# A chain of four transformer blocks on one core: local attention's GpSimd clears the next stage's tiles at its head, and the closing stage of test-time training folds an identity matrix into its last weights

## The chip, the core and the metric

One core of a Trainium2 chip runs the whole program. The metric is device microseconds (us) of one launch; the median of a few runs counts, and the profile comes from one execution of its own.

## What is computed

The input is x, 8 sequences of 1024 tokens with 256 channels, all in float32. Four blocks follow one another, each with a residual and a layer norm (no learned gain) around it:

```
x = LN(x + attention(x))                      # 16 heads of 16 channels, full 1024x1024 softmax
x = LN(x + ffn(x))                            # ffn: two layers, each of
      h = shift(x); q,k,v = h @ wqkv          #   windowed local attention, 8 heads of 64,
      q,k = l2norm, scale, rotary             #   a query window of 128 sees 2 windows of keys
      x = x + softmax(q k^T + mask) v @ wo
      x = x + (a * gelu(g)) @ w2 + b2         #   gated FFN on a layer-normed, shifted x
x = LN(x + ttt(x))                            # test-time training: a scan over 64 mini-batches of 16
x = LN(x + x @ W^T + b + (x @ V_r) @ C^T)     # a linear layer with a low-rank correction
```

The last line is where half of the change lies. The correction is folded ahead of the chunks into one 256x256 matrix, W^T + V_r C^T, which the kernel keeps as `w[3]`.

## The kernel before, in words

**Stages.** The program is a row of ten stages, each a function that allocates tiles and semaphores and returns a Job: attn_project (tile names pj), attn_core (co), attn_close (cl), window_attn (wa0), gated_ffn (gf0), window_attn (wa1), gated_ffn (gf1), ttt_project (tp), ttt_scan (ts), ttt_close (tc). `model` runs them one after the other with a barrier between. SBUF is used from two sides in turn: stage n+1 is built on the side of stage n-1, so it may load its constants while stage n runs, once the last stores of stage n-1 have landed. For that each Job has `finish` (wait for one's own last stores), `clear` (memsets on GpSimd, each of which counts up the semaphore `set_`), `constants` (loads on SyncE's DMA queue, some of which wait for `set_`) and `first` (first data loads).

**The order on an engine** is written by `pipelined(eng, n, steps)`: for each step s it issues the listed functions in the order of the list, each for tile s - lag. Every engine executes its own list in order; whatever stands behind a waiting instruction waits too. This holds for SyncE, which issues all DMAs.

**window_attn** (`run` from line 986) goes over 64 tiles of 128 tokens. TensorE's list is at line 1128: the transposes of the shifted input (`turn_x`, L1047), the product with v's weights (`project_v`, L1066), scores (L1088), products for q and k (L1057), output projection (L1125), transposes of the probabilities (L1102), `times_v` (L1114) and the transposes of the rotated q and k (`turn_unit`, L1074). SyncE's list: `load` (the two halves xf and xs of a tile, L953 and L954; for tile 1 it instead calls `before.finish` and `after.begin`, which issues all constants of the next gated_ffn), `load_mask` (L1020), `load_rest` (L1014), `prepare_next`, `store`. In gated_ffn's constants (from L1404) eight loads (L1405 to L1412) are followed by a wait for the two memsets of its `clear` (L1394 and L1395: the tiles zero and power), then two loads of w2 (L1414, L1415) and, in gf0 only, a store of zeros (L1417). GpSimd's list: `norm_p(1)` (L1223), `lengths` for k and q (the power, L1206, and the product, L1211), `norm_p(0)`, and `clear_next`, which for tile 1, at the end of step 1, waits for `before.finish` and does the next stage's memsets.

**ttt_close** (from line 2491) goes over 16 chunks of 512 tokens, each 4 rows of 128 by 256. A chunk passes five normalisations, i = 0 to 4, and three products with 256x256 weights, i = 1 to 3. For normalisation i VectorE runs `measure(i)`: for i > 1 it first adds the product's PSUM and a bias or residual into r[i] (L2778, two instructions), then statistics (L2784), aggregation (L2788) and the variance plus epsilon (L2790, 128x4 or 128x8). GpSimd's `root(i)` raises that to -0.5 (L2708), VectorE's `offset(i)` makes -mean*rstd (L2799, two SBUF operands), and ScalarE's `apply(i)` normalises (L2679). TensorE transposes (`turn`, L2642), ScalarE copies (L2688), and TensorE multiplies (`product`, L2654). GpSimd besides makes `scaled` (`gained`, L2715), r[1] (`joined`, L2722), xb = x + bias (`residual`, L2728) and yb = n[3] + bias (`residual_last`, L2734), each 4 instructions of 128x256 per chunk. The lags of the five normalisations are 0, 1, 3, 5 and 7, so 16 - 7 = 9 steps hold all five. The lists of VectorE and GpSimd:

```
[(measure, 0), (measure, 4), (offset, 0), (measure, 3), (offset, 4), (measure, 2), (offset, 3),
 (measure, 1), (offset, 2), (offset, 1)]
[(gained, 1), (root(0), 0), (root(4), NORM_LAG[4]), (joined, 1), (residual_last, NORM_LAG[4] - 1),
 (root(3), NORM_LAG[3]), (residual, NORM_LAG[3] - 1), (root(2), NORM_LAG[2]), (root(1), NORM_LAG[1])]
```

Below, a step of ttt_close is counted from one `measure(0)` to the next on VectorE. `measure(4)` waits for yb and for product 3, `apply(3)` waits until yb has been read off n[3]. Ahead of the chunks VectorE adds the low-rank product from PSUM into w[3] (L2757) and raises `bias_done` to 4, for which TensorE and GpSimd wait.

Of the kernel before, what the change touches and what calls it, by code (L numbers as in the profile page):

```python
# [11 lines left out]
ALU = mybir.AluOpType  # L12
# [3 lines left out]
P = 128  # L16
B, L, D = 8, 1024, 256
NT = B * L // P
# [858 lines left out]
def window_attn(nc, side, name, src, dst, wqkv, wo, q_scale, k_scale, rope, masks, masks0, ident):  # L877
# [108 lines left out]
    def run(before, after):  # L986
# [209 lines left out]
        def _(pool):  # L1196
# [29 lines left out]

            def clear_next(t, k, p):
                if isinstance(t, int) and t == 1:
                    before.finish(pool)
                    after.clear(pool)  # L1230

            pipelined(pool, NT, [(norm_p(1), 2), (lengths(1), 0), (lengths(0), 0), (norm_p(0), 1), (clear_next, 0)])

# [1257 lines left out]
def ttt_close(nc, side, z1, xq, xs, gain_row, post_w_col, post_b_col, wo, ln_w_col, ln_b_col, up_w, up_b_row,  # L2491
# [21 lines left out]
    xb = st.sb("xb", [P, TPC, D])  # L2513
    yb = st.sb("yb", [P, TPC, D])
    scaled = st.sb("scaled", [P, TPC, D])
# [17 lines left out]
    xb_done = st.sem("xb_done")  # L2533
    yb_done = st.sem("yb_done")
    turned = [None] + [st.sem(f"turned{i}") for i in (1, 2, 3)]
# [35 lines left out]
    def run(before, after):  # L2571
# [39 lines left out]
        def _(pe):  # L2611
# [10 lines left out]
            for c in range(DC):  # L2622
                pe.matmul(y_ps[3][c][:, 0], vt[:, c * P:(c + 1) * P], ct[:], start=True, stop=True).then_inc(bias_mm, 1)  # L2623
            pe.wait_ge(bias_done, 4)

# [36 lines left out]
        def _(act):  # L2662
# [3 lines left out]
            def apply(i):  # L2666
                def fn(t, k, p):
                    act.wait_ge(nb_done[i], t + 2)
                    if i == 0:
                        act.wait_ge(scaled_done, t * 4 + 4)  # L2670
                    elif i == 4:
                        act.wait_ge(stored[p], k * 64 + 64)
                    else:
                        act.wait_ge(turned[i], t * DC + DC)
                    if i == 3:
                        act.wait_ge(yb_done, t * 4 + 4)
                    src, dst = (z_in_sb[p] if i == 0 else r[i]), (out[p] if i == 4 else n[i])
                    for g in range(G[i]):
                        act.activation(groups(dst, i)[:, g], groups(src, i)[:, g], ACT.Identity,  # L2679
                                       bias=nb[i][:, g:g + 1], scale=rstd[i][:, g:g + 1]).then_inc(normed[i], 1)  # L2680
                return fn
# [13 lines left out]
        def _(pool):  # L2695
            pool.sem_inc(scaled_done, 4)
            pool.sem_inc(xb_done, 8)
            pool.sem_inc(yb_done, 4)
            for p in range(2):
# [29 lines left out]

            def residual_last(t, k, p):  # L2730
                pool.wait_ge(normed[3], t * G[3] + 3 * G[3])
                pool.wait_ge(summed[4], t * 2 + 4)
                for a in range(TPC):
                    pool.tensor_tensor(yb[:, a], n[3][:, a], bias[2][:], ALU.add).then_inc(yb_done, 1)  # L2734

            pipelined(pool, NC, [(gained, 1), (root(0), 0), (root(4), NORM_LAG[4]), (joined, 1), (residual_last, NORM_LAG[4] - 1),
                                 (root(3), NORM_LAG[3]), (residual, NORM_LAG[3] - 1), (root(2), NORM_LAG[2]),
# [3 lines left out]
        def _(ve):  # L2741
# [16 lines left out]
            ve.wait_ge(bias_done, 4)  # L2758
            wide_bias = bias[0][:].rearrange("r (a c) -> r a c", a=1).to_broadcast([P, 2, D])

            def measure(i):

                def fn(t, k, p):
# [5 lines left out]
                    if i == 3:  # L2769
                        ve.wait_ge(xb_done, t * 4 + 12)  # L2770
                    if i == 4:
                        ve.wait_ge(yb_done, t * 4 + 8)
                    if i > 1:
                        for j in range(2):
                            part = slice(2 * j, 2 * j + 2)
                            ve.wait_ge(y_mm[i - 1], t * 2 + j + 3)
                            b = (wide_bias, xb[:, part], yb[:, part])[i - 2]
                            ve.tensor_tensor(r[i][:, part], y_ps[i - 1][j][:], b, ALU.add).then_inc(summed[i], 1)  # L2778
# [158 lines left out]
```

## Time and profile before

| what | us |
|---|---|
| three runs, median (lowest to highest) | 5874.53 (5865.55 to 5879.39) |
| the profiled execution, its own time | 5866.69 |
| its span in the trace | 5864.8 |
| window_attn wa0, from the start of its first product to gf0's | about 1838 to 2787 |
| window_attn wa1 | about 3298 to 4248 |
| ttt_close | about 5512 to the end, 5865 |

The profile gives each engine's instructions with start and duration, the idle time before them and what released it. PE is TensorE's matmul side and PEld its weight loads, DVE VectorE, ACT ScalarE, POOL GpSimd, and SPq the DMA queue of SyncE. L1414 is line 1414 of the kernel. A row of the timeline may merge several instructions of one kind; "x8" says how many.

### The profile page before, as it was taken

The numbers are of one execution on the slowest core, as the hardware profiler recorded it, in microseconds if no ns is written. First come the engines' busy times: TensorE is split into PE (matmuls) and PEld (weight loads), VectorE is DVE, ScalarE is ACT, GpSimd is POOL, SyncE is SP. The second block draws the span as 40 slices with busy tenths as digits, with TensorE's granted clock in tenths as the row PEclk, the third lists the DMA queues.
The fourth block names the chain that finished last, engine by engine and source line by source line (L and its number), as shares of the span: only waits on it lengthen the run. The fifth ranks groups of instructions, "written<-read, shape, count | busy, mean of one in ns | idle before, by whom it ended". The sixth has DMA issues, their size and how long they took to land. (4 is left out here: it accounts for less than half of the span.)

```text
span 5864.8 us, 122136 instructions
## 1 busy us (share of the span) xinstructions
PE 5543.9 (95%) x34096; PEld 3142.2 (54%) x34096; DVE 3877.8 (66%) x9466; ACT 3170.2 (54%) x7351; POOL 2024.8 (35%) x2383
## 2 busy tenths in 40 slices
PE   9899999999987999999999899999999999888687
PEld 5222332223224666666555466666655556666566
DVE  7888888888846666666233466666634444488687
ACT  2277777777753666666111266666611122277576
POOL 2000000000014666666111266666522200066686
PEclk9799999999998999999999999999999999999888
DMA  7666655566534000101211101000122137655332
GB/s 221 141 82 84 85 81 77 81 86 84 80 88 152 30 29 29 32 29 32 82 54 46 39 29 31 30 29 29 38 86 72 61 109 239 223 184 172 120 106 77
DMA packets 510993, 495.21 MB, mean 84 GB/s; under 512 B 110784, under 2 KB 415264, under 8 KB 510880
## 3 DMA queue, kind: packets, MB, share of 16 engines
q1 hardware_dynamic: 510880, 493.87, 35.3%
q8 instruction: 51, 0.84, 0.1%
q14 instruction: 62, 0.51, 0.0%
HBM read 323.98 MB, written 168.39 MB: 84 GB/s over the span
## 5 line engine op out<-in xcount | busy, mean ns | idle before, releaser
L581 DVE TENSOR_REDUCE co_neg_max<-co_row_ps 128x1 f32<-128x1024 f32 x1024 | 1215.9, 1217 | 189.6 <-PE co_row_ps L466 187.8
L541 ACT ACTIVATE co_probs<-co_col_ps 128x512 f32<-128x512 f32 x2048 | 1117.8, 598 | 361.3 <-PE co_col_ps L483 334.8
L483 PE MATMUL co_col_ps<-co_q,co_k 99*128 99x512 bf16 x2048 | 706.4, 382 | 9.4 <-ACT co_probs L541 6.6
L1223 POOL TENSOR_TENSOR wa_probs<-wa_probs,wa_recip 128x512 f32<-128x512 f32 x512 | 521.4, 1039 | 459.9 <-DVE wa_recip L1269 459.9
L466 PE MATMUL co_row_ps<-co_k,co_q 96*128 96x512 bf16 x2048 | 632.3, 391 | 13.2 <-DVE co_idb L575 6.4
L1257 DVE CUSTOM_DVE_ANT_0 wa_sim<-wa_s_ps,wa_mask 128x256 f32<-128x256 f32 x1024 | 375.8, 414 | 397.1 <-PE wa_s_ps L1088 363.3
L1149 ACT ACTIVATE wa_probs<-wa_sim,wa_low 128x256 f32<-128x256 f32 x1024 | 510.3, 500 | 194.9 <-DVE wa_low L1257 194.9
L494 PE MATMUL co_o_ps<-co_probs,co_v 128*32 128x512 f32 x4096 | 545.5, 605 | 3.4 <-ACT co_probs L541 1.8
L483 PEld LDWEIGHTS co_col_ps<-co_q,co_k 99*128 99x128 bf16 x2048 | 195.3, 96 | 656.3 <-ACT co_probs L541 481.2
L565 POOL COPY co_v<-co_dense 128x512 f32<-128x512 f32 x32 | 19.6, 614 | 1428.7 <-DMA co_dense<-values 1428.7
L1660 DVE SCALAR_TENSOR_TENSOR gf_hg<-gf_a_ps,gf_bias,gf_ge 128x512 f32<-128x512 f32 x160 | 120.2, 751 | 580.7 <-PE gf_a_ps L1512 580.7
L1547 ACT ACTIVATE gf_ge<-gf_g_ps,gf_bias 128x512 f32<-128x512 f32 x160 | 109.9, 687 | 714.3 <-PE gf_g_ps L1512 714.3
L1057 PE MATMUL wa_qk_ps<-wa_w,wa_hT 128*128 128x512 f32 x1024 | 478.9, 611 | 1.0 <-ACT wa_hT L1138 1.0
L1206 POOL TENSOR_TENSOR wa_inv<-wa_ssq,wa_power 128x8 f32<-128x8 f32 x256 | 418.9, 1636 | 156.0 <-DVE wa_ssq L1296 142.4
L1169 ACT COPY wa_pT<-wa_p_ps 128x512 f32<-128x512 f32 x512 | 274.8, 589 | 321.9 <-PE wa_p_ps L1102 321.9
L466 PEld LDWEIGHTS co_row_ps<-co_k,co_q 96*128 96x128 bf16 x2048 | 197.5, 99 | 220.1 <-DVE co_neg_max L581 54.7
L1057 PEld LDWEIGHTS wa_qk_ps<-wa_w,wa_hT 128*128 128x128 f32 x1024 | 186.2, 192 | 230.9 <-issue 229.1
L1512 PE MATMUL gf_g_ps<-gf_hT,gf_wg 128*128 128x512 f32 x640 | 307.6, 603 | 1.8 <-ACT gf_hT L1560 1.8
L1211 POOL TENSOR_TENSOR wa_unit<-wa_turned,wa_inv 128x512 f32<-128x512 f32 x256 | 266.9, 1043 | 110.7 <-POOL wa_inv L1206 109.3
L1512 PE MATMUL gf_a_ps<-gf_hT,gf_wg 128*128 128x512 f32 x640 | 302.9, 596 | 0.0
L1530 PE MATMUL gf_y_ps<-gf_v,gf_hg 128*128 128x256 f32 x1280 | 293.4, 384 | 8.2 <-DVE gf_hg L1669 8.2
L1088 PE MATMUL wa_s_ps<-wa_kT,wa_qT 64*128 64x256 f32 x2048 | 292.3, 404 | 0.5 <-ACT wa_qT L1188 0.5
(239 smaller groups left out, 10049.8 us busy)
## 6 DMA issues: line engine op xcount, KB each, us to landing
co_q<-qk_parts SPq DMA_DIRECT2D x384, 128.0 KB, 8.5
co_k<-qk_parts SPq DMA_DIRECT2D x384, 128.0 KB, 11.2
ts_rc<-rec SPq DMA_DIRECT2D x63, 641.0 KB, 4.2
qk_parts<-pj_split SPq DMA_DIRECT2D x48, 512.0 KB, 4.2
rec<-tp_recs SPq DMA_DIRECT2D x16, 1028.0 KB, 5.5
wa_xr<-x SPq DMA_DIRECT2D x128, 128.0 KB, 2.0
x<-wa_out SPq DMA_DIRECT2D x128, 128.0 KB, 1.9
gf_x<-x SPq DMA_DIRECT2D x64, 256.0 KB, 3.4
```

The costliest lines, as they stand in the source:

```text
L466: mm = pe.matmul(row_ps[u % 2][:, half], q1[p][0:ROWS, h, qt * P:(qt + 1) * P], k1[p][0:ROWS, h, half * CH:(half + 1) * CH], start=True, s ...
L483: pe.matmul(col_ps[pos % 3][:], k2[p][0:K2, h, kt * P:(kt + 1) * P], q2[p][0:K2, h, qc * CH:(qc + 1) * CH], start=True, stop=True).then_in ...
L494: mm = pe.matmul(o_ps[32 * h:32 * h + 32, :], v[p][:, kt, h], probs[m % 4][:, h], start=(kt == 0), stop=(kt == KT - 1))
L541: act.activation(probs[m % 4][:, h], col_ps[place(m, h) % 3][:], ACT.Exp, scale=float(EA) ** -0.5).then_inc(col_read, 1)
L581: ve.tensor_reduce(neg_max[p][:, u:u + 1], row_ps[u % 2][:].rearrange("r a n -> r (a n)"), AXX, ALU.max, negate=True).then_inc(maxed, 1)
L1057: mm = pe.matmul(qk_ps[i][:], hT[p][:, c], w[:, c, i * INNER:(i + 1) * INNER], start=(c == 0), stop=(c == DC - 1))
L1149: act.activation(probs[p][:, h], sim[:, h], ACT.Exp, bias=low[:, h:h + 1], scale=-1.0, accum_out=total[:, h:h + 1]).then_inc(exped, 1)
L1206: pool.tensor_tensor(inv[:, i], ssq[:, i], power[:], ALU.pow).then_inc(inv_done[i], 1)
L1223: pool.tensor_tensor(part, part, recip[:, 2 * g:2 * g + 2].rearrange("r (h e) -> r h e", e=1).to_broadcast([P, 2, 2 * WIN]), ALU.mult).the ...
L1257: ve.tensor_tensor_reduce(out=sim[:, h], in0=s_ps[j][:, g % 2], in1=mask[p][:], scale=-1.0, scalar=3e38, op0=ALU.add, op1=ALU.min, accum_o ...
L1512: mm = pe.matmul(bank[:], wg[:, c, lo:lo + P], hT[p][:, c], start=(c == 0), stop=(c == DC - 1))
L1530: pe.matmul(y_ps[j][:, a], hg[:, m, lo:lo + P], v[:, m], start=(m == 0), stop=False)
```

## The change

In window_attn, GpSimd's `before.finish` and `after.clear` stand ahead of its list, not in a step at the end of tile 1. In ttt_close, the tile yb, its semaphore and `residual_last` are gone; VectorE adds the 128x128 identity onto the two diagonal blocks of w[3] ahead of the chunks, the product then gives n[3] + n[3] @ w[3], and `measure(4)` adds the bias row itself, broadcast over two rows of 128. TensorE waits for `bias_done` 6 in place of 4.

```
-            def clear_next(t, k, p):
-                if isinstance(t, int) and t == 1:
-                    before.finish(pool)
-                    after.clear(pool)
-
-            pipelined(pool, NT, [(norm_p(1), 2), (lengths(1), 0), (lengths(0), 0), (norm_p(0), 1), (clear_next, 0)])
+            before.finish(pool)
+            after.clear(pool)
+            pipelined(pool, NT, [(norm_p(1), 2), (lengths(1), 0), (lengths(0), 0), (norm_p(0), 1)])
...
-    yb = st.sb("yb", [P, TPC, D])
...
-            pe.wait_ge(bias_done, 4)
+            pe.wait_ge(bias_done, 6)
...
-                    if i == 3:
-                        act.wait_ge(yb_done, t * 4 + 4)
...
-            def residual_last(t, k, p):
-                pool.wait_ge(normed[3], t * G[3] + 3 * G[3])
-                pool.wait_ge(summed[4], t * 2 + 4)
-                for a in range(TPC):
-                    pool.tensor_tensor(yb[:, a], n[3][:, a], bias[2][:], ALU.add).then_inc(yb_done, 1)
-
-            pipelined(pool, NC, [(gained, 1), (root(0), 0), (root(4), NORM_LAG[4]), (joined, 1), (residual_last, NORM_LAG[4] - 1),
+            pipelined(pool, NC, [(gained, 1), (root(0), 0), (root(4), NORM_LAG[4]), (joined, 1), 
                                  (root(3), NORM_LAG[3]), (residual, NORM_LAG[3] - 1), (root(2), NORM_LAG[2]),
                                  (root(1), NORM_LAG[1])])
...
             ve.wait_ge(bias_done, 4)
-            wide_bias = bias[0][:].rearrange("r (a c) -> r a c", a=1).to_broadcast([P, 2, D])
+            for c in range(DC):
+                own = slice(c * P, (c + 1) * P)
+                ve.tensor_tensor(w[3][:, c, own], w[3][:, c, own], idf[:], ALU.add).then_inc(bias_done, 1)
+            wide_bias, last_bias = (bias[i][:].rearrange("r (a c) -> r a c", a=1).to_broadcast([P, 2, D]) for i in (0, 2))
...
-                    if i == 4:
-                        ve.wait_ge(yb_done, t * 4 + 8)
...
-                            b = (wide_bias, xb[:, part], yb[:, part])[i - 2]
+                            b = (wide_bias, xb[:, part], last_bias)[i - 2]
```

## Rows read from the trace of the kernel before

**Rows 1.** The page: busy time of each engine, its share, instructions.
```profile
PE 5543.9 (95%) x34096; PEld 3142.2 (54%) x34096; DVE 3877.8 (66%) x9466; ACT 3170.2 (54%) x7351; POOL 2024.8 (35%) x2383
```

**Rows 2.** The timeline, start of wa0: start us, us, engine, line, instruction [idle before].
```profile
1842.46 0.49 SPq L1412 DMA_DIRECT2D gf_idf<-ident  x1
...
1844.45 1.64 POOL L1206 TENSOR_TENSOR wa_inv<-wa_ssq,wa_power 128x8 f32<-128x8 f32 x1 [11.82 <-DVE wa_ssq L1296]
...
1865.06 1.11 PE L1074 MATMUL wa_qk_ps<-wa_idf,wa_unit 128*128 128x128 f32 x4 [2.46 <-POOL wa_unit L1211]
...
1867.30 0.38 SPq L1414 DMA_DIRECT2D gf_v<-w  x1
...
1869.12 0.43 SPq L954 DMA_DIRECT2D wa_xs<-x  x1
...
1872.91 0.48 PE L1047 MATMUL wa_ty_ps<-wa_idf,wa_xf 128*128 128x128 f32 x1 [6.74 <-DMA wa_xs<-x]
```

**Rows 3.** The timeline, the same place of wa1, TensorE alone.
```profile
3325.70 1.12 PE L1074 MATMUL wa_qk_ps<-wa_idf,wa_unit 128*128 128x128 f32 x4 [2.46 <-POOL wa_unit L1211]
3333.29 0.48 PE L1047 MATMUL wa_ty_ps<-wa_idf,wa_xf 128*128 128x128 f32 x1 [6.47 <-DMA wa_xs<-x]
```

**Rows 4.** Busy time by window inside wa0: window, length, PE, PEld, DVE, ACT, POOL, PEclk.
```profile
2000.00:2200.00 200.00, 200.00 (x1313) 133.73 (x1312) 137.73 (x420) 131.45 (x364) 130.82 (x113) 1.00 0.10 30
```

**Rows 5.** The timeline, TensorE's product with v's weights, tiles 0 and 1 of wa0.
```profile
1873.39 3.42 PE L1066 MATMUL wa_vo_ps<-wa_w,wa_hT 128*128 128x512 f32 x4
...
1888.56 1.98 PE L1066 MATMUL wa_vo_ps<-wa_w,wa_hT 128*128 128x512 f32 x4
```

**Rows 6.** Groups of instructions, ttt_close: count | busy us, mean ns | idle before.
```profile
L2734 POOL TENSOR_TENSOR tc_yb<-tc_n,tc_bias 128x256 f32<-128x256 f32 x64 | 44.6, 726 | 0.0
...
L2757 DVE TENSOR_TENSOR tc_w<-tc_y,tc_w 128x256 f32<-128x256 f32 x2 | 0.7, 416 | 0.0
```

**Rows 7.** The timeline of GpSimd, one full step of ttt_close.
```profile
5670.36 1.01 POOL L2708 TENSOR_TENSOR tc_rstd<-tc_var,tc_power 128x4 f32<-128x4 f32 x1 [1.84 <-DVE tc_var L2790]
...
5676.83 1.01 POOL L2708 TENSOR_TENSOR tc_rstd<-tc_var,tc_power 128x4 f32<-128x4 f32 x1
...
5680.56 1.99 POOL L2708 TENSOR_TENSOR tc_rstd<-tc_var,tc_power 128x4 f32<-128x4 f32 x2
```

**Rows 8.** The timeline of VectorE, the same step, up to the next measure(0).
```profile
5664.08 1.64 DVE L2784 BATCH_NORM_STATS2 tc_stats<-tc_z 128x6 f32<-128x128 f32 x8
...
5674.06 0.77 DVE L2799 SCALAR_TENSOR_TENSOR tc_nb<-tc_mv,tc_rstd 128x4 f32<-128x4 f32 x1
...
5677.89 0.68 DVE L2790 TENSOR_SCALAR tc_var<-tc_mv 128x4 f32<-128x4 f32 x1
...
5681.12 0.17 DVE L2790 TENSOR_SCALAR tc_var<-tc_mv 128x4 f32<-128x4 f32 x1
...
5682.72 0.54 DVE L2799 SCALAR_TENSOR_TENSOR tc_nb<-tc_mv,tc_rstd 128x4 f32<-128x4 f32 x1 [0.82 <-POOL tc_rstd L2708]
5683.19 1.63 DVE L2784 BATCH_NORM_STATS2 tc_stats<-tc_z 128x6 f32<-128x128 f32 x8
```

**Rows 9.** The timeline of VectorE, the steps before and after yb begins, and draining.
```profile
5573.61 1.63 DVE L2784 BATCH_NORM_STATS2 tc_stats<-tc_z 128x6 f32<-128x128 f32 x8
...
5589.55 1.63 DVE L2784 BATCH_NORM_STATS2 tc_stats<-tc_z 128x6 f32<-128x128 f32 x8
...
5601.10 2.04 DVE L2790 TENSOR_SCALAR tc_var<-tc_mv 128x4 f32<-128x4 f32 x1
...
5606.97 1.63 DVE L2784 BATCH_NORM_STATS2 tc_stats<-tc_z 128x6 f32<-128x128 f32 x8
...
5803.37 0.65 DVE L2790 TENSOR_SCALAR tc_var<-tc_mv 128x4 f32<-128x4 f32 x1
```

**Rows 10.** The timeline of TensorE in ttt_close: three products, then a wait.
```profile
5672.27 12.13 PE L2654 MATMUL tc_y<-tc_w,tc_xT 128*128 128x256 f32 x48
...
5687.14 1.09 PE L2642 MATMUL tc_turn<-tc_idf,tc_n 128*128 128x128 f32 x8 [1.86 <-ACT tc_xT L2688]
```

More of the change, by code:

```diff
@@ L2533, in ttt_close @@
     xb_done = st.sem("xb_done")
-    yb_done = st.sem("yb_done")
     turned = [None] + [st.sem(f"turned{i}") for i in (1, 2, 3)]
@@ L2697, in _ @@
             pool.sem_inc(xb_done, 8)
-            pool.sem_inc(yb_done, 4)
             for p in range(2):
```

## The prediction

> **What bounds the kernel now.** I read the page first. TensorE is busy for 95% of the span [rows 1], so a change elsewhere pays only where TensorE stands still. Then I read the two places that the change touches: the start of each window_attn, in the timeline and in the waits, and ttt_close, engine by engine.
>
> Start of wa0 [rows 2]: SyncE issues the last of eight constant loads at 1842.46 and nothing more until 1867.30, when the load of w2 goes out. It stood at the wait for GpSimd's memsets, which stand at the end of GpSimd's step for tile 1. The 24.3 us (1867.30 less 1842.95) cost nothing by themselves, but behind that wait stand the loads of tile 2. Its half xs is issued at 1869.12, TensorE ends its last transposes at 1866.17 (1865.06 and 1.11) and stands still for 6.74 us until that load lands. wa1 shows the same with 6.47 us [rows 3]. Further on, TensorE is busy for 200.00 of 200 us at a granted clock of 1.00 [rows 4], so a delay at the start is not made up later: it moves the stage's end.
>
> ttt_close is the one stage that TensorE doesn't bind. One step takes 5683.19 less 5664.08 = 19.11 us on VectorE [rows 8]. GpSimd begins root(4) at 5670.36 and has no gap up to the end of root(1), 5680.56 and 1.99 = 5682.55 [rows 7]. That looks like a GpSimd bound. But VectorE is nearly as full: its variance for root(1) is ready only at 5681.29 (5681.12 and 0.17) [rows 8], while the pair root(2), root(1) ends at 5682.55, so root(1), half of 1.99 us, began about 5681.56. It could begin at most 0.27 us earlier. Both engines bind at once.
>
> **Part 1, the clears first.** Removed: nothing. Moved: the wait for the previous stage's stores and two memsets, to the head of GpSimd's list. What is queued behind that wait is GpSimd's first power, which starts at 1844.45 after 11.82 us without work [rows 2]; SyncE makes the same wait and is already past it and past eight loads at 1842.46. So the wait has ended before GpSimd is needed, cost 0. On SyncE's queue two w2 loads, in wa0 a store of zeros, and the loads of tile 2 follow at about 1843; even with the 3.8 us that xs took from issue to use (1869.12 to 1872.91) it is there by 1850, 16 us early. The mask and xr of the next tiles wait for VectorE's scores and come within the step. What is late next? Nothing external: the transposes of tile 2 follow those at 1866.17. Gain 6.74 + 6.47 = 13.2 us.
>
> The clock adds a little. The four products after the pause take 3.42 us, the same ones a tile later 1.98 [rows 5]: 1.7 times as long, so mostly at the lower of the two levels, 1.2 against 2.4 GHz. The engine is cold already at 1865.06 (four transposes in 1.11 us), so without the pause some of the cold stretch lies behind it. The bounds are 0 and 1.44 us a stage; I take 0.5, as most of that stretch has still to be worked through. Part 1: 13.2 + 1.0 = **14.2 us**.
>
> **Part 2, no yb.** Removed: 64 GpSimd instructions of 726 ns, 44.6 us [rows 6], 2.90 us a chunk, and two waits. TensorE's products keep their number and shape. The bias row read by VectorE in yb's place costs the same, as the other operand is PSUM; I put it at 0. Added ahead of the chunks: two VectorE adds of 128x128. The trace doesn't show them; the nearest row is the 128x256 add at 416 ns [rows 6]. Bounds 0 and 0.83 us, I take 0.6, all on the path to the first measure(0). TensorE's wait for 6 is covered by that same work.
>
> A full step, replayed from measure(0) as zero with today's durations. GpSimd: root(4) at 6.3, joined 7.3 to 10.0, then root(3) at once to 11.2 (today 12.8 to 13.8 [rows 7]), residual 11.2 to 14.0. VectorE: offset(4) stood at 10.0 for 0.77 us (at 5674.06) [rows 8], held up by GpSimd's first yb add; it now meets only a root. I give it 0.2, gain 0.56. measure(2) then ends in its variance at 13.2 (today 13.8 (5677.89) [rows 8]), which still meets residual and ends with it at 14.0; offset(3) stands behind residual instead of inside it, gain 0.45. measure(1) keeps its 2.1 us, root(1) cannot start before it, gain 0.1. Sum 1.1 us, step 18.0. Against the full 2.90 us this is little, because VectorE takes over as the bound. The bounds of a step's gain: 0.1 (nothing but root(1)) and 1.6. The upper one is TensorE's loop: the three products take 12.13 us from 5672.27 and end at 5684.40; the chain of turns and copies that follows [rows 10] leaves about 5.4 us more, 17.5 in all. Nine such steps: 9.9 us.
>
> The trace holds a trial of its own [rows 9]. The step from 5573.61 has no yb and takes 15.94 us, the next one has yb but no measure(4) and takes 17.42, of which one variance at 5601.10 took 2.04 us instead of the 0.17 of an undisturbed one [rows 8]. I take 1.4 us for it. In draining, a variance takes 0.65 us under yb [rows 9], 0.48 too much; four steps, 1.9 us. The step between, number 16, gets 0.8 (offset(4) and half of offset(3)). Part 2: 9.9 + 1.4 + 1.9 + 0.8 - 0.6 = **13.4 us**.
>
> Those stretches are the place for a rule. The rows show that small VectorE instructions wait for GpSimd's adds: 0.77, 0.68 and once 2.04 us [rows 8, 9]. The Trainium skill, SBUF — State Buffer, "SBUF: two separate sides", says that VectorE in a two-port mode, or with two SBUF inputs, and GpSimd share a pair of ports by an exclusive lock, held by whichever starts first for its whole instruction. By that rule a blocked instruction would lose at most one add of 726 ns, and the 2.04 us row disagrees: it outlasted almost three. By the rule the sum stays, and the slower rival below would be nearly impossible; by the row it keeps a small chance.
>
> **The sum.** 14.2 + 13.4 = 27.6 us. The profiled execution took 5866.7 (its span 5864.8 and 1.9 around it), so it would be 5839.1. The median of the runs is 5874.5, 7.8 above it; against that I forecast **5847 us**.
>
> **The rivals.**
> - *ttt_close gains nothing*: VectorE is the bound already, and the freed port time goes to other collisions, as residual now falls on measure(2). For it speaks the 0.27 us above, against it the step of 15.94. Part 1 alone: 5874.5 - 14.2 + 0.6 = 5861. Chance 0.14.
> - *The start gains nothing*: another transfer or wait stands behind the one removed (the mask, which waits for VectorE's scores, or xs behind the bigger w2 load). Against it: 16 us of room. Part 2 alone: 5861. Chance 0.05.
> - *GpSimd was the only bound*: all 44.6 us come off. Against it: VectorE waits only 0.82 us before its last offset. 5874.5 - 14.2 - 44.6 + 0.6 = 5816. Chance 0.03.
> - *Slower: VectorE starved by GpSimd in every step.* With the phases moved, three small instructions a step (variances 3 and 2, the last offset) are locked out through a whole run of adds, at 2.04 us each where I have 0.4 (an estimate, between 0.17 and 0.68), 0.72 and 0.54: 4.4 us, a step of 22.4. That is 3.3 over today, 9 x 3.3 = 30 us lost against 16.3 won elsewhere (14.2 + 1.9 + 0.8 - 0.6): 5888. It decides from a step of 20.9. For it speaks one row [rows 9]; chance 0.03.
> - *The change doesn't do what it says* (SyncE still waits, as `finish` comes late): the time stays 5874 less part 2; counted with the second rival.
>
> My forecast, with part 2 between 7 and 19 us, has the remaining 0.75.
>
> **How the numbers follow.** Within the forecast the ends are 5874.5 - 13.2 - 7 = 5854 and 5874.5 - 16.1 - 19 = 5839. Two rivals at 5861 hold 0.19, and the runs of before spread by 14 us, 7 to either side, which a median only halves. The range is 5832 to 5863. About 0.2%, 11.7 us, is what a measurement of this kernel can tell from no change. Part 1 or part 2 alone, at 13 to 14 us, lies just past it, so I give a third of those 0.19 and a little of the forecast to no change: faster 0.84, same 0.12, slower 0.04.
>
> **What would show it.** In wa0 and wa1: the w2 load issued right after the identity's, at about 1843; no wait for xs before the transposes of tile 2; gf0's first product some 7 us nearer to wa0's. In ttt_close: no yb; steps of 18.0 us; root(3) right behind joined; VectorE's wait before the last offset 1.1 to 1.2 us in every step, though GpSimd is free; the first measure(0) 0.6 us later against the stage's start. It would be wrong if TensorE stood at another load in tile 2, if the step stayed at 19, or fell below 17.5.

## The result, and the profile after

The changed kernel takes **5833.08 us** (median of 6 runs, 5829.90 to 5835.26), the kernel before, run beside it, 5870.89 us (median of 6 runs, 5865.55 to 5879.73). The ratio is 0.9933 with a 95% interval of 0.9921 to 0.9945: faster by 37.8 us, where 27.6 had been forecast. The profiled executions stand at 5866.69 us before and 5835.26 us after, only 31.4 us apart: that of before is 4.2 us below its median, that of after 2.2 us above its own. This difference between pair and medians turned out to be the interesting part.

The page, busy times of the engines. Against [rows 1], GpSimd has lost 41.7 us and 64 instructions, and VectorE has two more:

```profile
PE 5533.8 (95%) x34096; PEld 3134.0 (54%) x34096; DVE 3870.0 (66%) x9468; ACT 3169.2 (54%) x7351; POOL 1983.1 (34%) x2319
```

**The start of wa0**, timeline (start us, us, engine, line, instruction, idle before); beside [rows 2]. From here on the lines of the later functions are lower by 3, those of ttt_close by 5 to 14:

```profile
1840.13 0.30 POOL L1391 MEMSET gf_zero<- 8x256 f32 x1 [6.19 <-DMA x<-cl_out]
...
1843.65 0.49 SPq L1409 DMA_DIRECT2D gf_idf<-ident  x1
1844.19 0.45 SPq L1411 DMA_DIRECT2D gf_v<-w  x1
...
1845.92 1.64 POOL L1206 TENSOR_TENSOR wa_inv<-wa_ssq,wa_power 128x8 f32<-128x8 f32 x1 [5.45 <-DVE wa_ssq L1293]
1846.07 0.45 SPq L954 DMA_DIRECT2D wa_xs<-x  x1
...
1866.62 1.12 PE L1074 MATMUL wa_qk_ps<-wa_idf,wa_unit 128*128 128x128 f32 x4 [2.46 <-POOL wa_unit L1211]
...
1867.53 0.42 PE L1047 MATMUL wa_ty_ps<-wa_idf,wa_xf 128*128 128x128 f32 x1
```

GpSimd's memset runs at 1840.13, released by the last store of the stage before, and GpSimd still waits 5.45 us for VectorE afterwards: the moved wait costs it nothing. The w2 load follows the identity's at once, xs is issued at 1846.07 and not 24 us later, and TensorE goes into the transposes of tile 2 without idle time. From wa0's first product to gf0's first product it was 949.4 us and is 942.8 (1839.31 to 2782.10); for wa1, 950.1 and 943.6. Together 13.2 us, as much as the two pauses. One pair of profiles is coarse for this: in the profiles of kernels with the same code there, such a stretch differs by 1.4 to 2.8 us. Over all 13 profiles wa0's is 950.10 us on average in the four kernels with the old start and 942.46 in the nine with a new one, wa1's 950.02 and 942.88: 14.8 us together.

**A full step of ttt_close**, timelines of GpSimd and then of VectorE; beside [rows 7, 8]:

```profile
5672.25 2.77 POOL L2714 TENSOR_TENSOR tc_r<-tc_scaled,tc_q 128x256 f32<-128x256 f32 x4
5675.22 1.02 POOL L2700 TENSOR_TENSOR tc_rstd<-tc_var,tc_power 128x4 f32<-128x4 f32 x1 [0.19 <-DVE tc_var L2777]
5676.21 2.78 POOL L2720 TENSOR_TENSOR tc_xb<-tc_x,tc_bias 128x256 f32<-128x256 f32 x4
5678.95 1.01 POOL L2700 TENSOR_TENSOR tc_rstd<-tc_var,tc_power 128x4 f32<-128x4 f32 x1
5681.14 1.01 POOL L2700 TENSOR_TENSOR tc_rstd<-tc_var,tc_power 128x4 f32<-128x4 f32 x1 [1.17 <-DVE tc_var L2777]
```

```profile
5682.32 0.54 DVE L2786 SCALAR_TENSOR_TENSOR tc_nb<-tc_mv,tc_rstd 128x4 f32<-128x4 f32 x1 [1.12 <-POOL tc_rstd L2700]
5682.93 1.64 DVE L2771 BATCH_NORM_STATS2 tc_stats<-tc_z 128x6 f32<-128x128 f32 x8
...
5692.49 0.42 DVE L2777 TENSOR_SCALAR tc_var<-tc_mv 128x4 f32<-128x4 f32 x1
5700.25 0.54 DVE L2786 SCALAR_TENSOR_TENSOR tc_nb<-tc_mv,tc_rstd 128x4 f32<-128x4 f32 x1 [1.12 <-POOL tc_rstd L2700]
5700.72 1.44 DVE L2771 BATCH_NORM_STATS2 tc_stats<-tc_z 128x6 f32<-128x128 f32 x7
```

A step is 5700.72 less 5682.93 = 17.8 us, against 19.1. Now GpSimd waits for VectorE before root(3) (0.19) and root(1) (1.17), and VectorE waits for GpSimd only before its last offset: 1.12 us for root(1), and then 0.54 us in an instruction that takes 0.16 alone. From the first `tc_w` instruction to the end the stage took 353.2 us (5511.63 to 5864.8) and takes 333.4 (5499.90 to 5833.3): 19.8 us less, where 13.4 had been forecast.

### The profile page after: what moved, and what is told of

Its sections match the earlier page's. It is cut to its first block and busy times, and to the rows that moved or that the text cites. A ratio compares the mean times of both kernels' runs of the same rounds, so it can differ in the third digit from the quotient of the medians.

```text
span 5833.3 us, 122033 instructions
## 1 busy us (share of the span) xinstructions
PE 5533.8 (95%) x34096; PEld 3134.0 (54%) x34096; DVE 3870.0 (66%) x9468; ACT 3169.2 (54%) x7351; POOL 1983.1 (34%) x2319
## 5 line engine op out<-in xcount | busy, mean ns | idle before, releaser
L466 PE MATMUL co_row_ps<-co_k,co_q 96*128 96x512 bf16 x2048 | 632.6, 391 | 13.3 <-DVE co_idb L575 6.3
## 6 DMA issues: line engine op xcount, KB each, us to landing
co_k<-qk_parts SPq DMA_DIRECT2D x384, 128.0 KB, 11.9
```

The costliest lines, as they stand in the source:

```text
L466: mm = pe.matmul(row_ps[u % 2][:, half], q1[p][0:ROWS, h, qt * P:(qt + 1) * P], k1[p][0:ROWS, h, half * CH:(half + 1) * CH], start=True, s ...
```

## The experiments

Medians are given with the lowest and highest run, and ratios with their 95% interval, always against the kernel before run in the same batch: 5870.42 us (5867.03 to 5875.68) in the first, 5869.52 (5861.86 to 5879.2) in the second, 5872.44 (5864.53 to 5882.08) in the third. "Stage" is ttt_close as measured above.

The theory after the result: the start gives 13.2, a step of ttt_close 1.3, and the 6 us that the pair of profiles doesn't show are stretches in which VectorE is locked out for much longer than one add, which the profile of before has once and the median run more often. The rivals: the rest comes from other stages or is chance; and what is gained in ttt_close comes from the wait for yb, not from GpSimd's time.

### 1. The kernel before once more

No edit.

> The kernel before, unchanged, profiled once more. The six runs of it so far lie in two clumps, 5865 to 5867 us and 5874 to 5880 us, and its profile came from the lower one, where one offset of VectorE took 2.60 us and one variance 2.04 us behind GpSimd's adds. Theory: the clumps are how often a small VectorE instruction is locked out like that in ttt_close; if this profile is of the upper clump, its ttt_close (353.2 us in the first profile) is longer by 8 to 12 us and shows several such instructions. Rival: the clumps come from elsewhere, and ttt_close is 353 us in either. Ratio to before 1.000, within 0.002.

Measured: 5870.65 us (5866.83 to 5873.56, 10 runs), ratio 0.9998 (0.9989 to 1.0007). Its ttt_close took 356.1 us, and three of its steps 21.2 us instead of 19.1. Here is the end of one of them, GpSimd and then VectorE:

```profile
5685.63 2.79 POOL L2715 TENSOR_TENSOR tc_scaled<-tc_n,tc_gain 128x256 f32<-128x256 f32 x4
```

```profile
5684.89 0.16 DVE L2799 SCALAR_TENSOR_TENSOR tc_nb<-tc_mv,tc_rstd 128x4 f32<-128x4 f32 x1 [0.46 <-POOL tc_rstd L2708]
5685.86 2.58 DVE L2799 SCALAR_TENSOR_TENSOR tc_nb<-tc_mv,tc_rstd 128x4 f32<-128x4 f32 x1 [0.82 <-POOL tc_rstd L2708]
5688.37 1.63 DVE L2784 BATCH_NORM_STATS2 tc_stats<-tc_z 128x6 f32<-128x128 f32 x8
```

And the end of the next one, which is not held up (timeline of both engines):

```profile
5706.00 0.16 DVE L2799 SCALAR_TENSOR_TENSOR tc_nb<-tc_mv,tc_rstd 128x4 f32<-128x4 f32 x1 [1.12 <-POOL tc_rstd L2708]
...
5706.76 2.79 POOL L2715 TENSOR_TENSOR tc_scaled<-tc_n,tc_gain 128x256 f32<-128x256 f32 x4
5706.98 0.55 DVE L2799 SCALAR_TENSOR_TENSOR tc_nb<-tc_mv,tc_rstd 128x4 f32<-128x4 f32 x1 [0.82 <-POOL tc_rstd L2708]
5707.59 1.64 DVE L2784 BATCH_NORM_STATS2 tc_stats<-tc_z 128x6 f32<-128x128 f32 x8
```

Both times the last offset starts 0.22 to 0.24 us behind the first of GpSimd's four adds. Once it ends with the first add (5706.98 and 0.55 = 5707.53), once with the fourth (5685.86 and 2.58 = 5688.44, the adds' end being 5688.42). Such a **lockout** costs 2.1 us of the step. The profile of before has it once in the last offsets (at 5759.33, 2.60 us), this one three times. Two more are 4.1 us; the stage is longer by 356.1 less 353.2 = 2.9 us, as the variance of 2.04 us [rows 9] is missing here, worth 0.75. That the number of lockouts changes from one execution to the next is shown by this; that it makes up the missing 6 us is not yet. My theory had put the stage 8 to 12 us longer in an upper clump of runs. Neither came: the runs of this batch lie between 5867 and 5876 us without a gap, and of the 5.2 us between the spans of the two profiles (5864.8 and 5870.0) ttt_close holds 2.9, while 2.2 arose in the stages ahead of it. Lockouts are one source of the spread, not the only one.

### 2. and 3. One part alone

`clears_only` is the kernel before with the change in window_attn alone:

```
-            pipelined(pool, NT, [(norm_p(1), 2), (lengths(1), 0), (lengths(0), 0), (norm_p(0), 1), (clear_next, 0)])
+            before.finish(pool)
+            after.clear(pool)
+            pipelined(pool, NT, [(norm_p(1), 2), (lengths(1), 0), (lengths(0), 0), (norm_p(0), 1)])
```

> Only GpSimd's clears are moved to the head; ttt_close is as before. Theory: 13.2 us less (6.6 and 6.5 us in the two local attentions), ratio 0.9977; the wait of TensorE for xs is gone in both. Rival: a part of the unexplained gain of the whole change lies here as well, then 17 us or more less.

Measured: 5857.16 us (5851.0 to 5860.61, 9 runs), ratio 0.9974 (0.9964 to 0.9984): 13.3 us less. Its profile has five lockouts in ttt_close (stage 360.4 us).

`fold_only` is the changed kernel with window_attn as before (the same lines, turned round).

> Only the identity's fold and the bias on VectorE; the clears are as before. Theory from the profile after: 19.8 us less in ttt_close than in the first profile, full steps 17.8 us, and against the median of before, whose upper runs are longer in this very stage, up to 24 us: ratio 0.9960 to 0.9966. Rival (the clumps lie elsewhere): 0.9966 to 0.9970 and this kernel has the two clumps too.

Measured: 5847.48 us (5846.51 to 5850.17, 5 runs), ratio 0.9959 (0.9945 to 0.9973): 22.9 us less. Its steps are 17.4 to 17.8 us, the stage 332.8, with no lockout. Its 5 runs spread by 3.7 us, the 23 of before by 8.7. The parts add up: 13.3 and 22.9 are 36.2, against 37.8 for both.

### 4. GpSimd's time without the wait for yb

`adds_unread` is the changed kernel with four adds of 128x256 per chunk put back at residual_last's place in GpSimd's list. They write a tile that nobody reads, and neither VectorE nor ScalarE waits for them:

```
+            def idle_adds(t, k, p):
+                if not (isinstance(t, int) and t == 0):
+                    pool.wait_ge(spare_done, t * TPC)
+                    pool.sem_inc(passed, 1)
+                for a in range(TPC):
+                    pool.tensor_tensor(spare[:, a], gain[:], bias[2][:], ALU.add).then_inc(spare_done, 1)
...
-(joined, 1), 
+(joined, 1), (idle_adds, NORM_LAG[4] - 1),
```

> The kernel after, and on GpSimd, in residual_last's old place, four adds of 128x256 per chunk that nobody waits for. Theory (what cost was GpSimd's time and the lock of its adds, not the wait for yb): the steps go back to 19.1 us and ttt_close to about 352 us, ratio to before about 0.998. Rival (the wait for yb on the way to measure(4) and apply(3) cost): the steps stay at 17.8 to 18.2 us, ttt_close at 334 to 338 us, ratio 0.9935 to 0.9945.

Measured: 5856.73 us (5851.12 to 5859.52, 8 runs), ratio 0.9976 (0.9965 to 0.9986). The stage takes 356.2 us, the steps 18.8 to 19.1 again, and three of them 21.1. All that part 2 had gained is gone, while the fold itself is kept: the time is that of `clears_only`, 5857.16 us. So the gain came from GpSimd's instructions and not from the wait for yb.

### 5. Memsets in the adds' place

`memsets_unread`: the same with `pool.memset(spare[:, a], 0.0)` over 128x768, which takes about as long (2.77 us for four) and reads nothing from SBUF.

> The kernel after, and on GpSimd, in residual_last's old place, four memsets of 128x768 per chunk (about as long as the adds of yb, but they only write) that nobody waits for. Theory (GpSimd's time in its queue costs, whatever it does): steps of about 19 us as with the unread adds, ttt_close 352 to 356 us, ratio 0.9975. Rival (only the lock of reading adds costs): steps of 18.0 us, ttt_close 334 to 338 us, ratio 0.994. In between, 18.3 to 18.6 us a step, if both count. Lockouts of 2.6 us in the last offset happen if they hang on the fuller queue; none if they need yb's reading adds.

Measured: 5852.16 us (5846.2 to 5854.64, 6 runs), ratio 0.9967 (0.9955 to 0.9978), stage 349.7 us, steps 18.9 to 19.4. The timeline of GpSimd and VectorE, one step:

```profile
5661.49 3.13 DVE L2786 TENSOR_SCALAR tc_var<-tc_mv 128x4 f32<-128x4 f32 x1
5661.82 2.77 POOL L2729 MEMSET tc_spare<- 128x768 f32 x4
5661.82 2.80 DVE L2795 SCALAR_TENSOR_TENSOR tc_nb<-tc_mv,tc_rstd 128x4 f32<-128x4 f32 x1
5661.90 2.73 DVE L2774 TENSOR_TENSOR tc_r<-tc_y,tc_bias 128x512 f32<-128x512 f32 x2
5664.70 1.41 DVE L2780 BATCH_NORM_STATS2 tc_stats<-tc_r 128x6 f32<-128x256 f32 x4
```

The same two instructions of VectorE in the changed kernel:

```profile
5674.62 0.43 DVE L2777 TENSOR_SCALAR tc_var<-tc_mv 128x4 f32<-128x4 f32 x1
...
5676.24 1.39 DVE L2771 BATCH_NORM_STATS2 tc_stats<-tc_r 128x6 f32<-128x256 f32 x4
```

Here the variance of measure(3), an instruction of 0.17 us, starts under the last instruction of `joined`, 0.33 us ahead of the first memset, and ends only when all four memsets have (5664.62 and 5664.59), and something like it happens in every full step. This is the mechanism of my slower rival, made certain at one place, and it costs 19.23 less 17.8 = 1.4 us a step, though the instruction is 3.0 us late. The rows show why it isn't more: the two additions of measure(2), 1.28 us in the changed kernel, end together with the held variance here, so from the variance to the next statistics VectorE needs 3.21 us against 1.62, only 1.6 more. It is no clean comparison of memsets with adds, since the phases of the step have moved too.

### 6. The last offset away from the run of adds, by GpSimd's order

`gained_later`: in the changed kernel GpSimd runs `gained` behind `root(0)`, so that VectorE's last offset meets no add.

```
-            pipelined(pool, NC, [(gained, 1), (root(0), 0), (root(4), NORM_LAG[4]), (joined, 1), 
+            pipelined(pool, NC, [(root(0), 0), (gained, 1), (root(4), NORM_LAG[4]), (joined, 1), 
```

> The kernel after with GpSimd's four adds of gained put behind root(0) in its list. Theory (VectorE binds a step, and its last offset is held up by gained's first add, 0.54 us instead of 0.16): a step 0.38 us shorter, 17.4 us, 9 steps and the ramp together 4 to 6 us less than the kernel after, ratio to before 0.9925. Rival (GpSimd is then too late for root(4), joined and root(3), or the adds meet the variances of measures 4 and 3): steps of 17.8 us or more, no gain or 2 to 4 us lost.

Measured: 5842.57 us (5840.83 to 5845.73, 5 runs), ratio 0.9955 (0.9941 to 0.9968), stage 343.9 us, 10.5 more than after. VectorE's timeline, one step:

```profile
5668.12 0.16 DVE L2786 SCALAR_TENSOR_TENSOR tc_nb<-tc_mv,tc_rstd 128x4 f32<-128x4 f32 x1 [1.11 <-POOL tc_rstd L2700]
...
5674.08 0.69 DVE L2777 TENSOR_SCALAR tc_var<-tc_mv 128x4 f32<-128x4 f32 x1
...
5677.91 0.58 DVE L2777 TENSOR_SCALAR tc_var<-tc_mv 128x4 f32<-128x4 f32 x1
```

The last offset takes its 0.16 us, but the collisions have moved to the variances, and `gained`, now later, makes everything behind it later; the first steps after the start suffer most (12.84, 12.83 and 14.94 us where the changed kernel has 10.33, 12.06 and 12.57).

### 7. The last offset away from it, by VectorE's order

`offset_late`: in the changed kernel VectorE runs `offset(1)` not at the end of a step but behind the next step's `measure(0)`.

```
-            pipelined(ve, NC, [(f(i), NORM_LAG[i]) for f, i in order])
+            steps = [(f(i), NORM_LAG[i]) for f, i in order[:-1]]
+            pipelined(ve, NC, steps[:1] + [(offset(1), NORM_LAG[1] + 1)] + steps[1:])
```

> The kernel after with the last offset of a step put behind the next step's measure(0) on VectorE, so that VectorE need not wait 1.11 us for root(1). Theory (VectorE alone binds): a step of 16.5 to 16.9 us, 9 to 12 us less. Rival (ScalarE's apply(1), which comes 1.3 us later, and TensorE's loop of 17.5 us bind next): steps of 17.5 to 17.8 us, 0 to 3 us less, or more than before if apply(1) holds up the copies.

Measured: **5823.64 us** (5821.73 to 5824.03, 5 runs), ratio 0.9920 (0.9906 to 0.9933), the best of all: its slowest run is below the fastest of the changed kernel (5829.90, in a batch of its own). The stage takes 323.4 us, the steps alternate between 16.95 and 16.65. The timeline of VectorE, then the products of TensorE:

```profile
5670.97 0.16 DVE L2786 SCALAR_TENSOR_TENSOR tc_nb<-tc_mv,tc_rstd 128x4 f32<-128x4 f32 x1
5671.58 1.64 DVE L2771 BATCH_NORM_STATS2 tc_stats<-tc_z 128x6 f32<-128x128 f32 x8 [0.45 <-issue]
...
5674.38 0.48 DVE L2786 SCALAR_TENSOR_TENSOR tc_nb<-tc_mv,tc_rstd 128x4 f32<-128x4 f32 x1 [0.15 <-issue]
...
5688.23 1.65 DVE L2771 BATCH_NORM_STATS2 tc_stats<-tc_z 128x6 f32<-128x128 f32 x8
```

```profile
5663.86 10.53 PE L2649 MATMUL tc_y<-tc_w,tc_xT 128*128 128x256 f32 x48
```

VectorE's wait of 1.12 us for root(1) is gone; measure(0) covers it. TensorE's three products, 12.13 us in [rows 10], take 10.53 here. That is no gain of this order, though: the kernel before has the same 10.53 one step ahead of [rows 10], and the difference is the granted clock. First its timeline of TensorE, then its busy time by window as in [rows 4], for the two parts of the row of 12.13 us:

```profile
5651.64 10.53 PE L2654 MATMUL tc_y<-tc_w,tc_xT 128*128 128x256 f32 x48
```

```profile
5672.20:5675.60 3.40, 3.40 (x10) 2.72 (x9) 3.22 (x11) 3.13 (x9) 3.40 (x6) 0.51 0.03 10
5675.60:5684.00 8.40, 8.40 (x40) 7.41 (x39) 6.77 (x27) 6.60 (x14) 8.40 (x12) 1.00 0.61 187
```

For 3.4 us the clock stood at 0.51, the lower of the two levels, and the eight products in it start every 0.43 us where the others start every 0.22.

### 8. The loads of tile 2 ahead, the clears left where they were

`load_first` is the kernel before, with SyncE issuing the loads of tile 2 ahead of the next stage's constants, so that they no longer stand behind the wait for the memsets:

```
-                if past(t, 2):
+                if isinstance(t, int) and t == 1:
+                    before.finish(sp)
+                    sp.wait_ge(xT_mm, 3)
+                    sp.sem_inc(passed, 1)
+                    load_x(sp, 2, 1, 0)
+                    after.begin(sp)
+                elif past(t, 3):
...
-                elif t == 1:
-                    before.finish(sp)
-                    after.begin(sp)
```

> The kernel before with one thing changed: SyncE issues the loads of tile 2's xf and xs ahead of the next stage's constants; GpSimd's clears stay where they were and SyncE still waits for them, 24 us. ttt_close is as before. Theory (the late load of xs was all that the wait cost): TensorE's pauses of 6.7 and 6.5 us go, 13.2 us less, ratio 0.9975, as with the clears alone. Rival (the mask or xr behind the wait are late next): a pause before tile 2's scores or its output remains, less than 10 us gained.

Measured: 5856.88 us (5850.67 to 5863.9, 7 runs), ratio 0.9978 (0.9967 to 0.9989): 12.6 us less. SyncE's queue, the timeline:

```profile
1846.30 0.43 SPq L954 DMA_DIRECT2D wa_xs<-x  x1
...
1850.59 0.49 SPq L1415 DMA_DIRECT2D gf_idf<-ident  x1
1873.81 0.38 SPq L1417 DMA_DIRECT2D gf_v<-w  x1
```

The queue still stands for 22.7 us (1850.59 and 0.49 to 1873.81) at the memsets, and it costs nothing: TensorE has no wait for xs any more. What cost 13 us was what stood behind the wait, not the wait.

### 9. The clears one tile earlier

`clears_after_tile0` is the kernel before with `t == 0` for `t == 1` in `clear_next`.

> The kernel before with the clears one step earlier, behind tile 0 of GpSimd's list instead of tile 1, not at the head. Theory (all that counts is that xs of tile 2 lands before TensorE is through with tile 1 at 1866): GpSimd gets there at about 1850.7, xs lands by 1856, and the whole 13.2 us come, ratio 0.9975, though SyncE still waits about 8 us. Rival (the head of the list matters, as the w2 loads in between get in the way of the tile's): a pause of TensorE for xs of 1 us and more.

Measured: 5858.42 us (5853.37 to 5862.98, 10 runs), ratio 0.9979 (0.9969 to 0.9988): 14.0 us less. SyncE's queue waits 8.3 us, w2 goes out at 1856.13 and xs at 1857.95, and TensorE comes to tile 2 at 1871.63 without waiting. The clears need not stand first, only early enough.

### 10. and 11. The lockout taken away from before and after

Both kernels get a wait in `gained` for the last offset of the step before, so GpSimd's four adds cannot start under it:

```
                 pool.wait_ge(normed[0], t * G[0] + 3 * G[0])
                 pool.wait_ge(summed[1], t * 4 + 4)
+                pool.wait_ge(nb_done[1], t + 1)
+                pool.sem_inc(passed, 1)
```

> The kernel before, with GpSimd's gained waiting until VectorE's last offset of the step is done, so that the offset never meets its adds. Theory (the clumps and part of the whole change's gain are lockouts of this offset, 2.06 us each, one to five of them in a profile): no 2.6 us offset, the offset at 0.16 us in every step, GpSimd's loop 0.35 us longer, a step 19.0 to 19.3 us, ttt_close 350 to 352 us in every run, and runs that lie within 5 us of each other; median 2 to 8 us less than before. Rival (the lockouts move on to other instructions, or the clumps have another source): some other variance or offset of 2 us and more, and the spread stays 10 us.

Measured: 5866.17 us (5863.75 to 5870.21, 11 runs), ratio 0.9989 (0.9980 to 0.9998): 6.3 us below the median of before, with the interval from 1 to 12. No lockout, the last offset 0.16 us in every step, steps of 18.8 and 19.4 in turn, stage 350.1. Apart from the lockouts the wait changed nothing: eight full steps take 152.5 us, and those of before 154.9, or 152.8 without their one lockout. The 11 runs spread by 6.5 us, the 21 of before in the same batch by 17.6.

> The same wait in the kernel after. Theory (VectorE binds the step and loses 0.38 us to gained's first add): a step of 17.4 us instead of 17.8, 3 to 5 us less than the kernel after, ratio to before 0.993. Rival (as when gained was put behind root(0), a later gained pushes joined onto the variances): 17.8 us or more.

Measured: 5835.34 us (5829.74 to 5840.01, 4 runs), ratio 0.9938 (0.9923 to 0.9954), stage 333.7 us. The same as after. The last offset is short again, but `gained` starts later and the collision comes later too, as the timeline of VectorE shows:

```profile
5702.32 0.16 DVE L2788 SCALAR_TENSOR_TENSOR tc_nb<-tc_mv,tc_rstd 128x4 f32<-128x4 f32 x1 [1.12 <-POOL tc_rstd L2700]
...
5704.91 0.56 DVE L2779 TENSOR_SCALAR tc_var<-tc_mv 128x8 f32<-128x8 f32 x1
```

The 4 runs of `after_gap` spread by 10.3 us, with no lockout in its profile: here too the spread has another source besides. So the wait takes some 6 us from the kernel that has lockouts and nothing that shows from the one that has none. Lockouts by profile, last offsets of 2.6 us: before 1, before_again 3, clears_only 5, adds_unread 3, load_first 2, clears_after_tile0 1; in the changed kernel, fold_only, memsets_unread, gained_later, offset_late and the two with the wait none.

## Why the prediction was right or wrong

Both places and both mechanisms were right, the sizes of part 2 were not. Two steps of the sum failed: the lockouts stood in it at nothing, where they are worth 5 to 7 us, and the other terms of ttt_close were sized at 13.4 us in sum, where 17.7 were measured. Of the 14 us between the forecast of 5847 and the measured 5833, another 3.6 are the median of before, 5874.5 from three runs and 5870.9 from six. Term by term, the measured side from the two profiled executions:

| term | forecast | measured |
|---|---|---|
| TensorE's two pauses | 13.2 | 13.2 |
| clock behind the pauses | 1.0 | 0 in this pair, about 0.6 over all profiles |
| nine full steps | 9 x 1.1 = 9.9 | 9 x 1.32 = 11.9 |
| first step with yb | 1.4 | 1.5 |
| step 16 and drain | 0.8 + 1.9 = 2.7 | 4.6 |
| adds of the fold | -0.6 | -0.3 |
| lockouts of the last offset | 0 | 2.1 in this pair, 5 to 7 otherwise (below) |

The ninth full step has no next measure(0) and is put at the mean of the other eight. The measured column of ttt_close adds to the 19.8 us of the stage; the two spans differ by 1.5 us less than 13.2 + 19.8, by small shifts outside these stretches (wa0 already began 1.3 us later).

**Part 1** came as argued. Experiments 8 and 9 show both halves of the reason: the late load is the whole cost, and any place early enough will do. The clock term did not show in this pair. The product with v's weights now starts without a pause and is still slow. The timeline of TensorE in wa0 and wa1:

```profile
1867.96 3.55 PE L1066 MATMUL wa_vo_ps<-wa_w,wa_hT 128*128 128x512 f32 x4
```

```profile
3321.79 3.62 PE L1066 MATMUL wa_vo_ps<-wa_w,wa_hT 128*128 128x512 f32 x4
```

The four take 3.55 us in wa0 against the 3.42 behind the pause [rows 5], and 3.62 in wa1 before and after. The transposes ahead had already run at a granted clock of 0.50, before and after, and these products run at 0.50 to 0.53: the slow stretch lies behind the pause's place with and without the pause. It is not so in every execution: in the wa0 of `clears_only`, `load_first` and `memsets_unread` the four take 3.03 to 3.13 us. Over all 13 profiles, tile 2's transposes to tile 3's take 15.6 us on average with the pause ahead and 15.4 without, about 0.3 us a stage, and single ones differ by 0.9 us. So the term lies between the 0 of this pair and my 1.0.

**The full step.** It is 17.8 us, not 18.0, and its picture is the one foretold: root(3) directly behind joined, VectorE's 1.12 us before the last offset, 0.54 in it. Eight full steps, before less after, give 12.61 us; without the one lockout of 2.06 it is 10.55, or 1.32 each where I had 1.1. The replay was too cautious in its collisions: the variance of measure(2), which I had ending only with residual, took 0.24 or 0.17 us (at 5696.04 0.24), not the 0.7 of before. The bias row that VectorE reads in yb's place cost nothing: the two additions of measure(4) take 1.29 us before and after. The upper bound of 1.6, from a TensorE loop of 17.5 us, was wrong as a bound: single full steps of the changed kernel and of `fold_only` took 17.4, and experiment 7 ran steps of 16.8 on average with the same products. I had read the 12.13 us of [rows 10] as what the products always take, and 1.6 us of it are the granted clock of 0.51 (experiment 7).

**The drain.** I had counted four variances held up by yb. In the timeline of VectorE before there are six of 0.65 to 0.76 us, and two offsets of 0.54 us:

```profile
5807.17 0.74 DVE L2790 TENSOR_SCALAR tc_var<-tc_mv 128x4 f32<-128x4 f32 x1
...
5828.30 0.75 DVE L2790 TENSOR_SCALAR tc_var<-tc_mv 128x4 f32<-128x4 f32 x1
...
5830.32 0.54 DVE L2799 SCALAR_TENSOR_TENSOR tc_nb<-tc_mv,tc_rstd 128x4 f32<-128x4 f32 x1 [1.22 <-POOL tc_rstd L2708]
```

After, three such are left:

```profile
5778.47 0.62 DVE L2777 TENSOR_SCALAR tc_var<-tc_mv 128x4 f32<-128x4 f32 x1
...
5790.32 0.62 DVE L2777 TENSOR_SCALAR tc_var<-tc_mv 128x4 f32<-128x4 f32 x1
...
5801.03 0.54 DVE L2786 SCALAR_TENSOR_TENSOR tc_nb<-tc_mv,tc_rstd 128x4 f32<-128x4 f32 x1 [1.11 <-POOL tc_rstd L2700]
```

The other variances are [rows 9] and those at 5815.78, 5819.68 and 5837.81, the other offset is at 5845.27. The six variances exceed 0.17 us by 3.3 in sum and the two offsets 0.16 by 0.8, 4.0 us; after, it is 1.3. That is 2.7 of the 4.6. Step 16 gives 1.4 of it (15.9 us before, 14.5 after), where I had 0.8; what makes up the last half microsecond I did not trace.

**The fold.** The two adds take 0.41 us from start to start, inside the bounds of 0 and 0.83; the first measure(0) came only 0.27 us later, as the wait ahead of it was 0.14 us shorter (VectorE's timeline):

```profile
5508.29 0.49 DVE L2747 TENSOR_TENSOR tc_w<-tc_w,tc_idf 128x128 f32<-128x128 f32 x2
5508.70 1.64 DVE L2771 BATCH_NORM_STATS2 tc_stats<-tc_z 128x6 f32<-128x128 f32 x8
```

**The lockouts: the step that failed.** I had seen one, the 2.04 us row [rows 9], and used it only as the price of a slower rival: after the change VectorE might be starved more. I never asked what it costs the kernel *before*, in whose median it is paid. The row itself belongs to the first step with yb, 17.42 us in that profile and 16.66 to 16.68 in those of experiments 1, 2, 8 and 9, which have the same list: 0.75 of the 1.5 us there is this lockout. All the others, of 2.1 us each, are the last offset's. Against the medians the gain is 37.8 us, from which the pauses' 13.2 and ttt_close's 17.7 without the last offset's lockout (19.8 less 2.1) leave 6.9, some three lockouts. Experiment 10 found such a sum directly: without lockouts the kernel before is 6.3 us faster. Both are rough: the gain's interval is 32 to 46 us, that of the 6.3 is 1 to 12. The profiles give a third figure. The five of kernels with the old ttt_close have 12 such lockouts, 2.4 or 5.0 us on average; their stage takes 355.0 us on average, that of the two with the new one 333.1, so 21.9 less. With the 14.8 of the two starts that is 36.7 of the 37.8. My 5847 rested on the profiled execution's single one, scaled to the median by adding 7.8 us to both sides, as though those 7.8 would stay; a part of them went with the change.

**The rule.** The Trainium skill, SBUF — State Buffer, "SBUF: two separate sides", has the shared port pair locked by whichever starts first, GpSimd or a VectorE instruction in a two-port mode or with two SBUF inputs, for its whole instruction. Held against the rows: 0.54 us, the end of the first add, is the case by that rule, and that of the last offset in every full step of the changed kernel. The 2.58 us of experiment 1 and the 3.13 us of experiment 5 are not: there the waiting instruction did not get its turn between four GpSimd instructions in a row. (Whether the variance of experiment 5, which has one operand, ran in a two-port mode the rows don't show.) Where they differ, the measurement stands: the cost of a collision is up to the length of the run of adds, not of one add.

**The rivals.** That ttt_close gains nothing is out by experiment 3 (22.9 us), that the start gains nothing by experiment 2 (13.3). That GpSimd was the only bound is out too: 44.6 us of adds were worth 17.7 and the lockouts. The slower rival had a real mechanism, with its sign in the wrong kernel: the adds taken away took the lockouts with them.

**What stays open.** What decides between 0.54 and 2.6 us. Offset and adds start alike, to 0.02 us, in both cases of experiment 1, and the wait right before, 0.82 us, is the same. One thing earlier differs: the wait before offset(2) is 0.46 us ahead of the long one and 1.12 ahead of the short one, as VectorE comes to it 0.7 us later or earlier. Over the full steps of the six profiles that have lockouts it parts the cases from one side: of 22 last offsets with 0.46 ahead 15 were held for 2.6 us, of 32 with 1.12 ahead none. So VectorE's being late, by a collision earlier in the same step, goes with the lockout without settling it. In the changed kernel offset(2) has no such wait and root(1) runs apart from root(2). No run set this alone, so it is a correlation only.

## What to carry to other kernels

When a wait on a DMA queue looks harmless, read what is queued behind it: 24 us of waiting for memsets cost 6.7 us because one 0.4 us load stood there, and moving either the load or the memsets removed it all. When VectorE and GpSimd run side by side, price a collision by the whole run of GpSimd instructions, look for small VectorE instructions that take 2 to 3 us in the kernel *before*, and take one more profile of it if its runs spread, as a single one may hold one such event or five. Where a small operation waits for another engine at the end of a step, try to put it behind the next piece of independent work: this one move (experiment 7) took another 9.4 us off the changed kernel. A merged row of products whose duration differs from step to step is to be read with the granted clock beside it before it serves as a bound.

## What the runs showed of the hardware

- A VectorE instruction of 128x4 elements (0.16 us alone) under four back-to-back GpSimd adds of 0.726 us took 0.54 us in most steps and 2.58 to 2.60 in others. The long ones started 0.20 to 0.24 us behind the first add, the short ones 0.20 to 0.23. The long ones came only where VectorE had waited 0.46 us and not 1.12 before its previous offset (15 of 22 against 0 of 32).
- Four back-to-back memsets of 128x768, which read nothing, held a VectorE instruction with one operand (the variance, 0.17 us alone) for 3.13 to 3.14 us in eight of ten steps and for 3.30 and 3.48 in the other two; it had started 0.33 us ahead of them (in the step shown), under the last of four additions.
- GpSimd's power instructions of 128x4 (1.01 us) did not hold up VectorE's small ones: the variance of [rows 8] that lies under two of them [rows 7] takes its 0.17 us. Over the 13 profiles none of the variances and offsets of ttt_close that started under such a power instruction, with no other GpSimd instruction beside it, took over 0.2 us.
- The same 48 products of TensorE took 10.53 us at a granted clock of 1.00 and 12.13 us where the clock stood at 0.51 for the first 3.4 us, in neighbouring steps of one execution.
